# Keys four apart in the transposed blocks, and a quarter of the probabilities moved by 4 transfers in place of 16

### What does this kernel compute?

```python
qkv = einsum('oc,bct->bot', qkv_w, group_norm(x)) + qkv_b      # layer 0
weight = softmax(einsum('bct,bcs->bts', q * scale, k * scale), axis=-1)
a = einsum('bts,bcs->bct', weight, v)
x = (x + proj_w @ a + proj_b) / sqrt(2)
...
q, k, v = split(x @ w_qkv + b_qkv)                             # layer 1
attn = softmax(einsum('bihd,bjhd->bijh', q, k) * scale, axis=2)
x = einsum('bijh,bjhd->bihd', attn, v) @ w_proj + b_proj + x
```

### What does the change do?

Before, block `t` of a chunk of 128 keys held keys 32t to 32t+31. Now it holds keys t, t+4, t+8 and so on: the transpose reads every fourth column. Key 4i+t then stands on partition i of a group, in block t, and belongs on partition 4i+t of `pt`. One transfer takes all four blocks of the 32 partitions of a group, whose 128 rows of 4 KB go to the 128 partitions in order. `pt` ends with the same content in the same place. A quarter is 4 transfers of 512 KB, where it was 16 of 128 KB, and the count that the waiters expect is a quarter of what it was.

```diff
         def landings(g):
 
-            return 16 * 16 * len([n for n in range(g + 1) if n % QUARTERS < SHUFFLED and n % 2 == g % 2])
+            return 4 * 16 * len([n for n in range(g + 1) if n % QUARTERS < SHUFFLED and n % 2 == g % 2])
@@ shuffle(g), SyncE
                 for a in range(4):
-                    for to in range(4):
-                        sp.dma_start(pt[g % 2][to * QUAD:(to + 1) * QUAD, a].rearrange("p c h i -> p (c h i)"),
-                                     blocks[g % 3][a * QUAD:(a + 1) * QUAD, to].rearrange("p c h b i -> p (c h b i)")).then_inc(landed[g % 2], 16)
+
+                    sp.dma_start(pt[g % 2][:, a].rearrange("p c h i -> p (c h i)"),
+                                 blocks[g % 3][a * QUAD:(a + 1) * QUAD].rearrange("p t c h b i -> p t (c h b i)")).then_inc(landed[g % 2], 16)
@@ turn(layer, u), VectorE
-                done = nc.vector.transpose(blocks[g % 3][:, :, :, u % 2, u // 2 % 2, :].rearrange("p t c i -> p c t i"), probs_of(layer, u).rearrange("p (c t i) -> p c t i", t=4, i=QUAD))
+                done = nc.vector.transpose(blocks[g % 3][:, :, :, u % 2, u // 2 % 2, :].rearrange("p t c i -> p c t i"), probs_of(layer, u).rearrange("p (c i t) -> p c t i", t=4, i=QUAD))
```

### Where does the old version spend its time?

One profiled execution on the slowest core, in us unless ns is written; L12 is line 12 of the kernel. 1 busy time (PEld: TensorE's weight loads), 2 busy tenths in 40 slices (PEclk: granted clock), 3 DMA queues, 4 the chain that ended last, 5 costly groups with the idle time before them and its releaser, 6 DMA issues. The chain is left out here.

```text
span 454.9 us, 9119 instructions; the slowest of 8 cores (450.4 to 454.9 us)
## 1 busy us (share of the span) xinstructions
PE 421.0 (93%) x3012; PEld 316.6 (70%) x3012; DVE 361.3 (79%) x491; ACT 271.5 (60%) x463; POOL 247.0 (54%) x232
## 2 busy tenths in 40 slices
PE   0399999999999999799999999999999999999895
PEld 0279777776767667576877877777676776767683
DVE  3776878899997889978664597799999779999442
ACT  1566676566557667536544677666656666565354
POOL 1005677566546768745236467665664566765401
PEclk9999999999999999989999999999999999999899
DMA  8400499988897998998500059999888887789843
GB/s 208 117 2 0 117 222 222 216 204 196 208 205 177 233 205 210 217 195 199 133 0 1 12 138 223 212 218 217 203 200 194 198 203 176 179 186 204 190 133 122
DMA packets 30718, 76.13 MB, mean 167 GB/s; under 512 B 8656, under 2 KB 9680, under 8 KB 30672
## 3 DMA queue, kind: packets, MB, share of 16 engines
q1 hardware_dynamic: 26928, 68.73, 64.7%
q10 hardware_dynamic: 3744, 6.82, 6.2%
HBM read 10.51 MB, written 2.10 MB: 28 GB/s over the span
## 5 line engine op out<-in xcount | busy, mean ns | idle before, releaser
L838 POOL TENSOR_SCALAR probs<-probs,row_inv 128x1024 f32<-128x1024 f32 x120 | 135.3, 1129 | 126.0 <-POOLq L837 55.1
L638 DVE TENSOR_REDUCE neg_max<-ps_scores 128x1 f32<-128x1024 f32 x128 | 153.5, 1201 | 46.3 <-DVEq L637 46.2
L500 ACT ACTIVATE probs<-ps_scores,neg_max 128x1024 f32<-128x1024 f32 x120 | 134.3, 1119 | 70.8 <-ACTq L496 70.5
L654 DVE STREAM_TRANSPOSE probs_blocks<-probs 128x1024 f32<-128x1024 f32 x120 | 147.3, 1228 | 3.7 <-POOL probs L838 3.7
L414 PE MATMUL ps_small<-probs_t,v_pixels 128*64 128x256 f32 x1024 | 120.4, 390 | 5.7 <-issue 4.9
L383 PE MATMUL ps_scores<-k_heads,q_heads 64*128 64x512 f32 x768 | 106.2, 408 | 2.5 <-ACT probs L500 1.1
L414 PEld LDWEIGHTS ps_small<-probs_t,v_pixels 128*64 128x64 f32 x1024 | 75.3, 140 | 47.4 <-issue 16.7
L383 PEld LDWEIGHTS ps_scores<-k_heads,q_heads 64*128 64x128 f32 x768 | 67.6, 184 | 32.8 <-issue 11.9
L351 PE MATMUL ps_small<-xs,w_k 128*128 128x512 f32 x192 | 49.0, 406 | 4.2 <-DVE xs L738 3.8
L365 PEld LDWEIGHTS ps_small<-w_v,xs 128*128 128x128 f32 x384 | 46.8, 191 | 4.3 <-issue 4.3
L365 PE MATMUL ps_small<-w_v,xs 128*128 128x256 f32 x384 | 49.4, 286 | 0.0
(11 more groups left out here) (79 smaller groups left out, 358.2 us busy)
## 6 DMA issues: line engine op xcount, KB each, us to landing
probs_t<-probs_blocks SPq DMA_DIRECT2D x480, 128.0 KB, 2.9
w_stage<-w ACTq DMA_DIRECT2D x26, 256.0 KB, 4.5
acc<-x SPq DMA_DIRECT2D x8, 256.0 KB, 6.3
probs_t<-w SPq DMA_DIRECT2D x4, 256.0 KB, 10.2
y<-acc SPq DMA_DIRECT2D x4, 256.0 KB, 2.9
y<-acc SPq DMA_DIRECT2D x8, 128.0 KB, 1.9
w_stage<-w SPq DMA_DIRECT2D x2, 256.0 KB, 10.2
per_partition<-pm SPq DMA_DIRECT2D x1, 20.0 KB, 7.2
```

Of the source, the lines that this page charges most:

```text
L500: nc.scalar.activation(probs_of(layer, u), ps_s[n % SLOTS][:], ACT.Exp, bias=neg_max[:, u % 2:u % 2 + 1], accum_out=row_sum[:, u % 2:u % 2 ...
L638: nc.vector.tensor_reduce(neg_max[:, u % 2:u % 2 + 1], ps_s[(2 * layer * STEPS + u) % SLOTS][:], AX_X, ALU.max, negate=True).then_inc(max_ ...
L654: done = nc.vector.transpose(blocks[g % 3][:, :, :, u % 2, u // 2 % 2, :].rearrange("p t c i -> p c t i"), probs_of(layer, u).rearrange("p ...
L838: nc.gpsimd.tensor_scalar(probs_of(layer, u), probs_of(layer, u), row_inv[:, u % 8:u % 8 + 1], 1.0, ALU.mult, ALU.mult).then_inc(probs_rea ...
```

### What were the times without the change?

| | before |
|---|---|
| time, median of 3 runs | 458.48 us (457.02 to 475.25) |
| the profiled execution's own time | 456.61 us |
| its span, slowest core | 454.9 us |
| TensorE matmul busy | 421.0 us (93%) |
| VectorE busy | 361.3 us (79%) |
| ScalarE busy | 271.5 us (60%) |
| GpSimd busy | 247.0 us (54%) |
| share of the 16 DMA engines, SyncE's queue | 64.7%, 26928 packets, 68.73 MB |

### What did the forecast say?

TensorE was taken to set the pace, busy 302.5 of 310 us, with transfers close behind. Earlier landings win 3 us, the transpose is unchanged: 458.5 - 3 = 455.5 us, range 448 to 470 us.

### Did it help?

Run time went up by 12.3%.

The change made the kernel slower. The two kernels' runs beside each other gave 515.15 us (median of 4 runs) against 465.35 us (median of 4), and without the disturbed runs, in which the cores of one die had a lower clock, the ratio is 1.123, 95% interval 1.109 to 1.138. The profiled execution took 512.35 us, its span is 510.6 us, and all eight cores lie between 509.1 and 510.6 us.

What follows compares the result with a forecast made beforehand.

Steps and rivals of the forecast that it cites:

- The step that failed: VectorE's transposes, 1.228 us each, 120 times: reading with a stride of 16 bytes was taken to leave their time unchanged.
- The rival: VectorE: strided read slows the 120 transposes; 0.61 us more each, 74 us, ends near 490 us; chance 0.26 (slower by over 2%).
- the reckoning with the spare time: VectorE in the stretches: 310 - 272.2 = 37.8 us spare, which 0.3 us more on each of 120 transposes would use up.
- The bound before: In four stretches of 310 us TensorE is busy 302.5 us and sets the pace; at most 7.5 us to win.
- The gain of 3 us from the transfers: Quarters land 1 to 3 us earlier through fewer issues; TensorE recovers 3 us, in the stretches and at two layer ends.
- the assumption that the engines work as fast on the same rows in another grouping: DMA engines: bytes and row length stay, so a quarter of 2.1 MB still takes 10 us at the same rate.

### Why was the prediction wrong?

**The main cause** of the loss is that each of the 120 transposes on VectorE, reading with a step of 16 bytes, took 2.069 us in place of 1.228. With this read alone and the old transfers the kernel took 512.9 us against 456.3, ratio 1.1245, which is all of the 1.123 of the full change. That VectorE's time alone does it is shown by the kernel before with a contiguous read of 0.875 us, whose result nobody uses, added behind each transpose: 512.8 us. After the change VectorE is busy for 308.0 of 310 us in the stretches between the start, the step between the layers and the end, and TensorE waits 30.6 us for exponentials that wait for VectorE's maxima, where it waited 1.1 us.

**The step that failed** is the one that took the strided read as costing nothing ("I take it as unchanged"). It rested on no row: all of VectorE's costly operations in the trace before read contiguous columns. A run whose transposes read with steps of 4 to 128 bytes put a rule in its place for this instruction: 1.23 us at steps of 4 and 8 bytes, about 2.0 to 2.15 us at 16 bytes and above. The Trainium skill, page "SBUF — State Buffer", section "Door 1: The DMA port swizzle (why `[64,N]` ≈ `[32,N]`)", describes lines of 16 bytes that want at least two accesses each, with a penalty for each access that goes on to a new line. The measured threshold agrees with that: at 8 bytes two reads fall into a piece of 16 bytes, at 16 bytes one. The same passage calls a step of up to 4 float32 free. Here a step of 4 added 0.84 us to 1.23 us, and the measurement decides.

**The rival was the right mechanism, with too small a size.** The prediction named a slower transpose as the strongest way to the other side, put the spare time of VectorE at 37.8 us in 310 us of the stretches, and priced half as much again, 0.61 us each, at about 490 us. The measured growth is 0.84 us each, 101 us in all. VectorE's busy time rose by less, 456.0 - 361.3 = 94.7 us, as the records of neighbouring instructions overlap by 0.08 to 0.09 us and more of them touch after the change. Its idle time in 310 us of the stretches fell from 37.8 to 2.0 us. So the reckoning with the spare time held, and what it lacked was the size of the growth: 455.5 + 94.7 - 37.8 gives 512.4 us, where the profiled execution took 512.35. That it meets so closely is partly luck, for the 455.5 still has a gain of 3 us in it that did not come. The chance of 0.26 for slower was too low for a price that no row bore out, and the range ended at 470 us though the text had reckoned with 490.

**The bound before** was read rightly: TensorE was busy for 302.5 of 310 us, so there was little to win. But VectorE was busy for 272.2 of the same 310 us, next behind it, and 120 of its instructions were touched; the forecast itself gave this no weight.

**The gain of 3 us from the transfers** did not come. The prediction expected 4 issues of 0.6 us, 2.4 us of the queue for a quarter instead of 9.5, the last piece asked for 7 us earlier, and the quarter landed 1 to 3 us earlier. The issues of a quarter held the queue for 7.8 us on average (10.1 before), and its last piece was asked for 5 us earlier. The quarter landed later all the same: 14.2 us after its first issue in the full change, 14.7 us with the large transfers alone, 13.3 us before. One packet of 4 KB, of which there are as many as before, took 316 ns with the large transfers alone where it had taken 280, so the assumption that the engines work as fast on the same rows in another grouping was wrong by 13%. With the large transfers alone the kernel took 459.5 us, 0.75% more than before (0.41 to 1.08%). Nor was there as much to win as was taken: of the 16.7 us before the multiplication with the probabilities, which are waits of the weight loads, TensorE's multiplications stood still for only 4.9 us, in two waits that both ended with a landing. In the full change the cost of the transfers is hidden: with the strided read alone the ratio is 1.1245 and with the full change 1.123, the same within their intervals, and TensorE waits 0.3 us for landings. That VectorE's slower pace leaves the transfers the time for it is argued, not shown by a run of its own.

### What carries over to other kernels?

Before a data layout is changed to save transfers, price the access pattern that it puts on every compute instruction: here 16 bytes between the elements read cost an instruction 68% more, while 8 bytes cost nothing. An engine at 88% in the stretches is the next bound, and a term on it has to be multiplied by its count before it is set to zero. Fewer and larger transfers are no gain in themselves where bytes and rows stay the same; look at how busy the DMA engines are and at when the last piece lands. A median times a count is no sum: here 4 issues with a median of 2.25 us held the queue for 7.8 us and not for 9.

### What did the runs show of the hardware?

- A block transpose of 128 x 1024 float32 on VectorE takes 1.22 to 1.23 us when it reads with a step of 4 or 8 bytes, and 1.98 to 2.15 us with a step of 16 to 128 bytes. The extra time, 0.75 to 0.92 us, comes at the threshold and does not grow with the step.
- In the full change, of four issues in a row, each of a 512 KB transfer with 128 rows of 4 KB between two places in the on-chip memory, the first held the queue of SyncE for 0.54 us and the others for 0.61, 3.9 and 2.6 us (medians of 30); an issue of 128 KB with 32 such rows held it for 0.59 us. As the first has the same size, the long ones are not explained by the making of a large transfer. What they wait for was not tried.
- All issues of 480 transfers of 128 KB held the queue for 303.6 us, those of 120 transfers of 512 KB with the same bytes for 234.7 us.
- The same rows in 120 transfers from 32 to 128 partitions took the DMA engines 323 us, in 480 transfers from 32 to 32 partitions 294 us: one packet of 4 KB took 316 ns on average and 280. Each transfer has 16 packets of 4 bytes besides its rows. Why the rows take longer is open.
